# A decoder layer on one core: values of attention computed for four heads and one token tile at a time, and a new order of the last periods

### Which function is being tuned?

```python
qkv = einsum('bnd,ed->bne', x, w_qkv)            # w_qkv: 3 * 16 * 128 rows of 256
q, k = rope(q), rope(k)                          # 16 heads of 128
att = softmax(where(window of 64, q @ k.T / sqrt(128), -inf))
y = einsum('bni,di->bnd', att @ v, w_o)
x = layernorm(x + y)
query, key = ctx @ Wq.T + bq, ctx @ Wk.T + bk    # ctx: 4 x 256 x 128
x = layernorm(x + x @ softmax(query @ key.T).T)
out = x @ weight.T + 16 * lora(x, gates = top 2 of softmax(x @ gate_w.T))
x = layernorm(x + out)
```

### What does the change do?

From unit 8 on, values are made for four heads (512 columns of weights) and one tile of 128 tokens at a time, and two periods ahead: period 6 makes the values 6 and 7, period 7 makes 8 and 9, and period p from 8 on makes p + 2, so that periods 30 and 31 have none. Two buffers hold four units' values each; the second is the place of the cross-attention's queries and keys. Value weights are loaded and split earlier (`V_AT`). The cross-attention's transposes move two periods later (from 7, 9, 11, 13 to 9, 11, 13, 15). Pieces of periods 25 to 28 are reordered, the third norm of sequences 0 and 1 goes from periods 27 and 28 to 30 and the end, and the last two periods' order on TensorE and ScalarE changes.

```diff
-        vals = sb("vals", [P, 2, 2, 2, 2 * HD])
+        vals = sb("vals", [P, 2 * PAIR * 2])
-        xq_sb = sb("xq", [P, TOK])
-        xk_sb = sb("xk", [P, TOK])
+        xqk = sb("xqk", [P, 2 * TOK])
+        xq_sb, xk_sb = xqk[:, 0:TOK], xqk[:, TOK:2 * TOK]
+        def four_vals(n):
+            return (vals, xqk)[1 - n // 4 % 2][:, :].rearrange("p (t n) -> p t n", t=4)
+        def pair_vals(u):
+            return vals[:, :].rearrange("p (a b m n) -> p a b m n", a=2, b=2, m=2)[:, u // 2 % 2, u % 2, :, :]
+        def values_of(p):
+            return p if p < 7 else p + 1 if p == 7 else p + 2
+        def more_values(p):
+            return {6: 7, 7: 9}.get(p)
+        V_AT = {-1: 1, 1: 2, 2: 3, 3: 4, 4: 5, 6: 6, 7: 7}
@@ SyncE
-                if p % 2 and (p + 3) // 2 < GROUPS:
-                    load_v((p + 3) // 2)
+                if p in V_AT:
+                    load_v(V_AT[p])
@@ TensorE
+            def four_values(n):
+                four, tok = n // 4 * 4, n % 4 * P + half(n) * PAIR
+                heads = slice(four % HALF * HD, (four % HALF + 4) * HD)
+                for k in range(KT):
+                    mm = three_passes(bank_v[:, :], (x_hi[:, k, tok:tok + P], x_lo[:, k, tok:tok + P]),
+                                      (v_hi[:, k, heads], v_lo[:, k, heads]), k == 0, k == KT - 1)
+                return mm
+            def v_project(n):
+                if n < 8:
+                    pe.wait_ge(lo_done[WV], group(n) + 1)
+                elif n < HALF:
+                    pe.wait_ge(lo_done[WV], 2 * (n // 4) + 2)
+                elif n == HALF:
+                    pe.wait_ge(x2lo_done, 1)
+                wait(pe, v_copied, n)
+                (pair_values if n < 8 else four_values)(n).then_inc(v_ready, 1)
@@ TensorE, attend
-                pe.wait_ge(v_copied, 2 * (u // 2) + 2)
+                pe.wait_ge(v_copied, 2 * (u // 2) + 2 if u < 8 else 4 * (u // 4) + 4)
@@ TensorE, between
-                pe.wait_ge(v_copied, p + 1)
+                pe.wait_ge(v_copied, values_of(p) + 1)
+                if more_values(p):
+                    v_project(more_values(p))
-                if p in (7, 9, 11, 13):
-                    cross_transposes((p - 7) // 2)
+                if p in (9, 11, 13, 15):
+                    cross_transposes((p - 9) // 2)
                 if p == 25:
+                    x2_transposes(B1)
+                if p == 26:
+                    gates(B1)
+                if p == 27:
                     lora_transposes(B0)
-                if p == 26:
+                if p == 28:
                     feed_forward(B0)
-                if p == 27:
-                    x2_transposes(B1)
-                if p == 28:
-                    gates(B1)
@@ TensorE, main loop and end
-                v_project(p)
+                v_project(values_of(p))
             scores(UNITS - 2)
-            bank_v_free(UNITS - 3)
-            v_project(UNITS - 2)
             transposes(UNITS - 3)
             out_project(UNITS - 6)
             scores(UNITS - 1)
             attend(UNITS - 3)
-            v_project(UNITS - 1)
+            out_project(UNITS - 5)
             transposes(UNITS - 2)
-            out_project(UNITS - 5)
+            out_project(UNITS - 4)
             attend(UNITS - 2)
-            out_project(UNITS - 4)
             transposes(UNITS - 1)
@@ VectorE
                 if p == 27:
+                    ranked_b1 = gate_ranks(B1)
+                if p == 28:
+                    gate_weights(B1, ranked_b1)
+                if p == 30:
                     ln3_sums(B0)
-                if p == 29:
-                    ranked_b1 = gate_ranks(B1)
-                if p == 30:
-                    gate_weights(B1, ranked_b1)
@@ ScalarE, main loop
-                first_in(p)
+                if p == UNITS - 2:
+                    copy_probs(p - 1)
                 exps(p)
-                if has_piece(p):
-                    copy_values(p)
+                if p == UNITS - 1:
+                    copy_probs(p - 1)
+                elif has_piece(p):
+                    copy_values(values_of(p))
                     if p >= 1:
                         copy_probs(p - 1)
-                else:
+                elif p < UNITS - 2:
                     copy_probs(p - 1)
-                    copy_values(p)
+                    copy_values(values_of(p))
...
             head_high(UNITS - 1)
+            norm_apply(B0, in_rows, x3_done_act)
             copy_fed(B1)
```

More of the change, by code:

```diff
@@ L324, in k_project, with pair_values @@
                 project(bank_k, 1, u).then_inc(k_ready, 1)
-            def v_project(u):
+            def pair_values(u):
                 g, b = group(u), u % 2
-                if loads_vo(u):
-                    pe.wait_ge(lo_done[WV], g + 1)
-                wait(pe, v_copied, u)
                 for m in range(2):
-                    tok = half(u) * PAIR + b * SEQ + m * P
+                    tok = b * SEQ + m * P
                     for k in range(KT):
@@ L336, in v_project @@
                                           [v_part(v, g)[:, k, :] for v in (v_hi, v_lo)], k == 0, k == KT - 1)
-                mm.then_inc(v_ready, 1)
+                return mm
[5 more added lines that the diff above has]
+                                      (v_hi[:, k, heads], v_lo[:, k, heads]), k == 0, k == KT - 1)
+                return mm
+            def v_project(n):
[7 more added lines that the diff above has]
+                (pair_values if n < 8 else four_values)(n).then_inc(v_ready, 1)
             def scores(u):
@@ L368, in attend @@
             def attend(u):
-                pair, j = u // 2 % 2, u % 2
                 if u in bank_t:
                     pe.wait_ge(head_done, u)
-                pe.wait_ge(v_copied, 2 * (u // 2) + 2)
+                pe.wait_ge(v_copied, 2 * (u // 2) + 2 if u < 8 else 4 * (u // 4) + 4)
                 pe.wait_ge(t_copied, u + 1)
@@ L375, in attend @@
                     o = b * SEQ
-                    v = vals[:, pair, b, :, j * HD:(j + 1) * HD]
+                    if u < 8:
+                        v = pair_vals(u - u % 2 + b)[:, :, u % 2 * HD:(u % 2 + 1) * HD]
+                    else:
+                        v = four_vals(u)[:, 2 * b:2 * b + 2, u % 4 * HD:(u % 4 + 1) * HD]
                     pe.matmul(bank_o[:, o:o + P + WINDOW], v[:, 0, :], probs_T[:, b, P:TW],
@@ L523, in bank_v_free @@
                     pe.wait_ge(energy_copied, p + 1)
-                if p in (7, 9, 11, 13):
-                    pe.wait_ge(mix_copied, (p - 7) // 2 + 1)
+                if p in (9, 11, 13, 15):
+                    pe.wait_ge(mix_copied, (p - 9) // 2 + 1)
                 if p == 19:
@@ L538, in bank_v_free @@
                 if p == 25:
+                    pe.wait_ge(x2T_copied, end(B1))
+                if p == 26:
+                    pe.wait_ge(ff_copied, end(B1))
+                if p == 27:
                     pe.wait_ge(lT_copied, end(B0))
-                if p == 26:
+                if p == 28:
                     pe.wait_ge(x3_summed, end(B0))
[L542 to L545, removed]
             keep_busy()
@@ L928, in normalise, with copy_values @@
                 last.then_inc(probs_done, 1)
[L930 to L934, removed]
+            def copy_values(n):
+                act.wait_ge(v_ready, n + 1)
+                if n < 8:
+                    dst = pair_vals(n).rearrange("p m n -> p (m n)")
+                    wait(act, o_ready, 2 * (n // 2) - 2)
+                else:
+                    dst = four_vals(n)[:, n % 4, :]
+                    act.wait_ge(o_ready, n // 4 * 4 - 4)
+                act.activation(dst, bank_v[:, :], ACT.Copy).then_inc(v_copied, 1)
             def add_bias(n):
@@ L1016, in has_piece @@
             def has_piece(p):
[L1018 to L1022, removed]
+                return p < BATCH or p in (6, 7, 9, 11, 13, 15) or 19 <= p <= 28
             def between(p):
@@ L1026, in between @@
                     copy_energy(p)
-                if p in (7, 9, 11, 13):
-                    copy_mix((p - 7) // 2)
+                if more_values(p):
+                    copy_values(more_values(p))
+                if p in (9, 11, 13, 15):
+                    copy_mix((p - 9) // 2)
                 if p == 19:
@@ L1041, in between @@
                 if p == 25:
+                    copy_x2T(B1)
+                if p == 26:
+                    copy_gates(B1)
+                if p == 27:
                     copy_loraT(B0)
-                if p == 26:
+                if p == 28:
                     copy_fed(B0)
[L1045 to L1048, removed]
             def last_in(p):
@@ L1087, in _ @@
                     o_high((p - 1) // 2)
-                if p % 2 == 0 and p // 2 + 1 < GROUPS:
-                    v_high(p // 2 + 1)
+                if p - 1 in V_AT:
+                    v_high(V_AT[p - 1])
                 if p == 5:
@@ L1205, in between @@
```

(10 more changed lines are left out.)

### Where does the old version spend its time?

How to read it: one execution, slowest core, us unless ns; L and a number is a source line. 1 busy time by engine, 2 the same in 40 slices (tenths; PEclk the granted TensorE clock), 3 DMA queues, 4 the chain that set the end, 5 groups by cost and what they waited for, 6 DMA issues and landing times.

```text
span 318.8 us, 6340 instructions
## 1 busy us (share of the span) xinstructions
PE 305.9 (96%) x2004; PEld 280.4 (88%) x2004; DVE 248.0 (78%) x847; ACT 214.1 (67%) x683; POOL 164.1 (51%) x164
## 2 busy tenths in 40 slices
PE   7989999999999998999999999999999999999992
PEld 6679889989898897999999999999999999989881
DVE  3798888888889888787778888888877687861673
ACT  3568777777785877867666656667766557694362
POOL 1647666586687574767554444435244555300223
PEclk9999999999999999999999999999999999999997
DMA  7441222242432111120111001100011100000001
GB/s 255 165 132 69 67 68 66 68 138 67 162 104 68 44 41 50 35 66 33 36 34 35 33 33 36 35 25 10 34 34 35 35 2 33 3 0 0 2 34 66
DMA packets 9808, 17.94 MB, mean 56 GB/s; under 512 B 1200, under 2 KB 2480, under 8 KB 9648
## 3 DMA queue, kind: packets, MB, share of 16 engines
q1 hardware_dynamic: 9632, 17.28, 16.8%
q10 hardware_dynamic: 144, 0.26, 0.2%
HBM read 16.49 MB, written 1.05 MB: 55 GB/s over the span
## 4 chain that ended last, share of the span: by engine, by line
issue 25%; POOL 13%; PE 12%; DVE 7%; ACT 7%; POOLq 0%; ACTq 0%; DVEq 0%
POOL qr L1145 5%; POOL kr L1145 5%; ACT probs L917 3%; PE bank_y L282 2%; POOL qk_lo L1129 2%; DVE rope L639 1%; DVE rope L638 1%; DVE rope L637 1%; PE bank_o L377 1%; PE bank_v L282 1%; PE bank_q L282 1%; PE bank_k L282 1%; ACT probs L927 1%; POOL rstd L1171 1%; PE bank_o L379 1%
## 5 line engine op out<-in xcount | busy, mean ns | idle before, releaser
L1129 POOL TENSOR_TENSOR qk_lo<-stage,qk_hi 128x512 fp32r<-128x512 f32 x32 | 41.2, 1289 | 113.1 <-ACT qk_hi L881 113.1
L917 ACT ACTIVATE probs<-masked,nmin 128x128 f32<-128x128 f32 x128 | 50.4, 395 | 64.6 <-DVE nmin L650 31.1
L650 DVE CUSTOM_DVE_ANT_0 masked<-bank_s,mask 64x128 f32<-64x128 f32 (+1 forms) x192 | 50.3, 287 | 1.4
L1145 POOL TENSOR_TENSOR qr<-rope 128x512 f32<-128x512 f32 x32 | 41.3, 1291 | 5.0 <-DVE rope L639 4.9
L1145 POOL TENSOR_TENSOR kr<-rope 128x512 f32<-128x512 f32 x32 | 41.7, 1304 | 3.2 <-DVE rope L639 3.2
L927 ACT ACTIVATE probs<-probs,rinv 128x128 f32<-128x128 f32 x128 | 40.8, 390 | 1.4 <-DVE rinv L671 1.0
L282 PE MATMUL bank_v<-v_hi,x_hi 128*128 128x256 f32 x128 | 40.3, 315 | 0.0
L282 PE MATMUL bank_y<-o_hi,head_hi 128*128 128x256 f32 x128 | 36.7, 287 | 0.0
L282 PE MATMUL bank_y<-o_hi,head_lo 128*128 128x256 f32 x128 | 36.2, 283 | 0.0
L282 PE MATMUL bank_y<-o_lo,head_hi 128*128 128x256 f32 x128 | 36.2, 283 | 0.0
L282 PE MATMUL bank_v<-v_lo,x_hi 128*128 128x256 f32 x128 | 36.1, 282 | 0.0
(11 more groups left out here) (198 smaller groups left out, 890.7 us busy)
## 6 DMA issues: line engine op xcount, KB each, us to landing
stage<-w_qk_dram SPq DMA_DIRECT2D x31, 256.0 KB, 2.6
stage<-w_v_dram SPq DMA_DIRECT2D x8, 256.0 KB, 2.7
stage<-w_o_dram SPq DMA_DIRECT2D x8, 256.0 KB, 2.9
acc<-x_nat_dram SPq DMA_DIRECT2D x1, 1024.0 KB, 5.0
rope<-x_T_dram SPq DMA_DIRECT2D x2, 256.0 KB, 3.9
acc<-ctx_T_dram SPq DMA_DIRECT2D x1, 512.0 KB, 5.1
acc<-x_T_dram SPq DMA_DIRECT2D x1, 512.0 KB, 5.0
out_dram<-acc SPq DMA_DIRECT2D x2, 256.0 KB, 2.5
```

The lines of the kernel that those rows point to most:

```text
L650: return dve.tensor_tensor_reduce(cols(masked[rows, b, o:o + S0]), scored, cols(mask[rows, o:o + S0]), -SCALE, 3e38, ALU.add, ALU.min, nmi ...
L917: last = act.activation(probs[:, u % 2, b, o], masked[:, b, o], ACT.Exp, bias=nmin[:, b, c:c + 1], scale=-1.0, accum_out=rsum[:, 2 * b + c ...
L1129: pool.tensor_tensor(qk_part(qk_lo, u), staged(u % 2), qk_part(qk_hi, u).bitcast(F32), ALU.subtract).then_inc(lo_done[u % 2], 1)
L1145: pool.tensor_tensor(dst[:, u % 2, :], rope[:, n, :], rope[:, n + 1, :], ALU.add).then_inc(rotated, 1)
```

### How long did it take before?

| what | before |
| --- | --- |
| time, median of 3 runs | 321.09 us (321.07 to 321.10) |
| the profiled execution, its time and its span | 320.86 us, 318.8 us |
| granted TensorE clock, mean | 0.994 |
| TensorE busy | 305.9 us (96%) |
| VectorE busy | 248.0 us (78%) |
| ScalarE busy | 214.1 us (67%) |
| GpSimd busy | 164.1 us (51%) |
| copy of one unit's values by ScalarE (32 of them), median | 577 ns |
| ScalarE busy, 60 to 100 us and 140 to 180 us | 32.0 and 26.3 us of 40 |

### What was predicted before the run?

The prediction took TensorE to bound the kernel in mid-kernel: 321.1 - 1.5 (wider value matmuls) + 0.1 = 319.7 us, with the moved values and gaps roughly cancelling, in a range of 318.5 to 321.2 us.

### Did it help?

Change in run time: -1.3%.

| what | before | after |
| --- | --- | --- |
| time, median of 4 runs each | 321.08 us (321.07 to 321.10) | 316.98 us (316.86 to 317.06) |
| ratio, 95% interval | | 0.9873 (0.9858 to 0.9887) |
| span of the profiled execution | 318.8 us | 315.0 us |
| granted TensorE clock, mean | 0.994 | 0.995 |
| TensorE busy, matmuls | 305.9 us, 2004 | 304.2 us, 1860 |

The kernel became 4.1 us faster, 1.3%. The forecast was 319.7 us, within 318.5 to 321.2 us.

A forecast was written before the change was run, and what follows sets the result against it.

The forecast's parts named there:

- In mid-kernel TensorE is the limit: From 140 to 180 us TensorE is busy all 40 us; a microsecond off its stream ends the kernel a microsecond sooner.
- 1.5 us from matmuls of 512 columns: From unit 8 on, six wide matmuls replace twelve narrow ones: about 0.06 us for each of 24 units, 1.5 us.
- Moving two units' values to periods 6 and 7 costs there what it saves at the end: Values of two units, 2.9 us, leave the last two periods for 6 and 7, at equal cost unless gaps change.
- Gaps in the last periods roughly cancel: Two TensorE waits go; about 1 us comes before the last scores, held by rotated keys until 279.67 us; 0.3 us in doubt.
- The waits of 0.35 and 0.57 us: TensorE's waits for unit 29's transposed probabilities and for a value copy before unit 30's attention; both were to go.
- Moving the first norm out of period 28 may give a few tenths: Taking the first norm out of period 28 may give back a few tenths of a microsecond.
- The way to slower: value weights split in consecutive periods press on ScalarE and GpSimd: Consecutive splits of weights 3 to 5, plus two copies in periods 6 and 7: 2.7 us if ScalarE limits, about 322.4 us.

### Why was the prediction right about the direction and wrong about the size?

The change made the kernel 4.1 us faster (321.08 to 316.98 us), where 1.4 us had been forecast. The main cause of what was missed is a collision of VectorE with GpSimd in the kernel before, which the change happens to remove. (A period is TensorE's round for one unit, 8.25 us where nothing disturbs it.) Two VectorE instructions, a pair that normalises cross-attention weights, took 2.11 us in periods 9 and 11 instead of 0.88 us, because an addition of GpSimd ran beside them; TensorE then waited in periods 10 and 12, which lasted 9.7 us each. In the changed kernel the pairs took 0.88 and 1.14 us and these periods 8.2 and 8.6 us: 2.6 us less. With GpSimd's centring of the mix (it takes the mean off the cross-attention's matrix) moved two periods later, alone, in the kernel before, one pair fell to 0.88 us, the next period from 9.70 to 8.48 us and the time by 1.3 us. With the value weights loaded and split earlier, alone, the other pair fell to 1.14 us and its next period from 9.72 to 8.68 us. That is 2.3 of the 2.6 us; 0.1 us is the width of the value matmuls, and the rest wasn't traced. With 2.6 us of idle GpSimd work put into the changed kernel, both pairs were stretched to 1.9 us and the time rose by 1.7 us.

Point by point:

- **"In mid-kernel TensorE is the limit", and a microsecond taken from its stream is a microsecond of the kernel.** Right for the stretch from 140 to 260 us, where TensorE is busy all the time. This is the step that failed, since it was read from one window, 140 to 180 us. In the window from 100 to 140 us it was busy for 37.98 us, and the 2.0 us missing are the waits of periods 10 and 12. After the change it is 39.88 us. The forecast counted what is taken from TensorE's stream, and put at nothing the waits in it that moved GpSimd work could remove. Of the two parts that removed them, it saw in the earlier split of value weights only load, and of the later centring, which the diff as shown leaves out, it says nothing.
- **1.5 us from matmuls of 512 columns.** Mechanism right, and the price of 0.06 us a unit too: twelve narrow matmuls measure 1.57 us, six wide ones 1.51 us. 24 times 0.06 us is 1.4 us, and 1.3 us of it show in the periods other than 12. Period 12 is limited by the wait for the copy of values, and wide matmuls only lengthen that wait. The changed kernel with matmuls of 256 columns took 318.04 us, so the net worth is 1.0 to 1.1 us. That the weight loads which fall away bring nothing of their own holds as well: a kernel that still makes them lost no more than that.
- **Moving two units' values to periods 6 and 7 costs there what it saves at the end.** At the end it saved 2.9 us, as said. It cost less than that in the middle. Periods 6 to 8 grew by 1.5 us, and by 2.0 us if the 0.44 us of cross-attention transposes that left period 7 are added back. Before, periods 6 and 8 were 0.5 and 0.2 us longer than an undisturbed period. After, period 8 lasts 8.19 us, and in periods 6 and 7 the moved values stand ahead of the attention, which no longer waits. That they filled those waits fits the rows, but was not tested alone. In the changed kernel with narrow matmuls these periods cost 2.2 us on the same count, so at equal width the move brought 0.8 us, the second part of the miss.
- **Gaps in the last periods roughly cancel.** Right in the sum, with one reason wrong. The waits of 0.35 and 0.57 us are gone, and TensorE now waits 0.77 us ahead of the last scores, where about 1 us had been named. The rotated keys don't hold them: the addition `kr` ends at 278.42 us, and the scores start at 278.99 us, after VectorE's last mask (278.85 us) of the bank that they go to:

```profile
278.99 0.46 PE L382 MATMUL bank_s<-kr,qr 128*128 128x128 f32 x2 [0.77 <-DVE nmin L686]
```

- **Moving the first norm out of period 28 may give a few tenths.** Nothing of it is seen: periods 25 to 29 together took 45.45 us before and 45.19 us after, and five periods' width accounts for that. The long period goes with the dense layer's matmuls, from 26 (10.83 us) to 28 (10.78 us).
- **The way to slower: value weights split in consecutive periods press on ScalarE and GpSimd.** It exists, at a smaller price than the 2.7 us named. With the value weights moved earlier, alone, in the kernel before, periods 4 to 8 grew by 1.7 us, and the kernel was 0.5 us slower in spite of the 1.0 us that it won in period 12. In the changed kernel the 0.5 us of periods 4 and 5 are left.

Together: 1.3 us from the width of 24 units, 2.5 us from the rest of periods 10 and 12, 0.8 us from the moved values, less 0.5 us in periods 4 and 5 and 0.2 us ahead of period 4. That makes 3.9 us by rounded numbers, and the two profiled spans differ by 3.8 us.

What remains unsettled: the 0.2 us ahead of period 4 have no cause here. In the changed kernel with idle GpSimd work, whose lists are the same up to there, period 4 starts at 46.15 us and not at 46.35 us, so they don't look like part of the change. Why period 12 keeps 0.4 us more than period 10 was followed only to the copy of values, behind a pair that is still 1.14 us long.

### What carries over to other kernels?

Before pricing a change by the stream of the bottleneck engine, look at that engine's busy time window by window and account for every wait in it: a change may be worth more by what it does to such a wait than by what it is for. Compare the duration of the same instruction from one occurrence to the next; where the longest is three times the shortest (here 0.48 and 1.51 us), ask what holds it up, here another engine; a mean over the group hides it. An engine that is idle for half of the span can still cost time by when it works: moving its work, or the work beside it, can cure one collision and make another, so list all occurrences after the move.

### What did the runs show of the hardware?

Two VectorE scalar_tensor_tensor of 128x256 fp32 elements, both of whose tensor inputs lie in SBUF, take 0.88 us alone, 0.48 us each with some overlap. They took 1.14 us where a GpSimd tensor_tensor ended 0.46 us into the pair, and 1.86 to 2.12 us where one or two ran across it, in the kernel before, in the changed one with idle work, and with the pair moved. GpSimd's instruction was then 1.47 or 1.48 us in some cases, against 1.29 us elsewhere. In period 9 before, the longer of the pair took 1.51 us and ended at 96.67 us, 0.28 us after the addition (94.91 + 1.48 = 96.39 us). The traces of the seven kernels hold fourteen such stretched instructions, of 0.67 to 1.57 us, and every one ended 0.28 or 0.29 us after a GpSimd tensor_tensor that was under way when it started. So the VectorE instruction waited for GpSimd's to end, and the two did not share.

`head_lo`, a VectorE instruction that reads one of its inputs from PSUM, was not held up. It keeps its 0.69 us beside GpSimd's `qr` in the kernel before:

```profile
100.95 0.69 DVE L675 TENSOR_TENSOR head_lo<-bank_o,head_hi 128x512 fp32r<-128x512 f32 x1
```

```profile
100.83 1.28 POOL L1145 TENSOR_TENSOR qr<-rope 128x512 f32<-128x512 f32 x1
```

The Trainium skill has a rule for both, on the page "SBUF — State Buffer", section "Who interferes with whom": a DVE instruction with two SBUF inputs contends with a GpSimd instruction that reads SBUF, while one with at most one SBUF input, outside the two-port modes, does not. It calls the ports that the two engines share an exclusive lock. The trace agrees, in the 2.11 us of the pair, in its end after GpSimd's and in the 0.69 us of `head_lo`.
